# Earlier issue of three accumulating mask transfers, and one wait per batch, in a cross-attention and routed-FFN kernel

### Which function is being tuned?

```python
# x, ctx: (4, 512, 512) f32; mask: (4, 1, 512) f32; gate_w: (1251, 512); vector_pool: (1250, 33, 512)
def xattn(input, weight, bias):            # per batch, fp8 e4m3 quantise and dequantise by the tensor's amax
    return jnp.einsum('bmk,bkn->bmn', fp8_qdq(input), fp8_qdq(weight)) + bias
def ffn(x, gate_w, gate_b, vector_pool):
    max_idx = jnp.argmax(jnp.einsum('bsh,vh->bsv', x, gate_w) + gate_b, axis=-1)
    replacement = vector_pool[jnp.minimum(max_idx, 1249), 16]
    return jnp.where((max_idx == 1250)[..., None], x, replacement)
x = x + xattn(layernorm(x), ctx, mask)     # the mask is the bias, broadcast over the 512 rows of a batch
x = x + ffn(layernorm(x), gate_w, gate_b, vector_pool)
```

### Which lines change?

The transfers of the masks of batches 0, 1 and 2 are issued behind the z tiles 10 and 11 on GpSimd, each with waits for its own z tiles. The mask of batch 3 keeps its place. VectorE waits for a batch's mask ahead of the first product's addition of that batch, and no longer for all of them ahead of step 0. The arithmetic is the same.

```diff
             def add_mask(b):
-                if b == 0:
-                    pool.wait_ge(st_done, NT)
-                    pool.wait_ge(z_done, NT - len(POOL_Z))
-                    pool.wait_ge(z_pool_done, len(POOL_Z))
+                pool.wait_ge(z_done, sum(t not in POOL_Z for t in range((b + 1) * TB)))
+                pool.wait_ge(z_pool_done, sum(t in POOL_Z for t in range((b + 1) * TB)))
                 pool.dma_start(x_sb[:, b * TB:(b + 1) * TB, :],
                                mask[b:b + 1, 0:1, :].to_broadcast([P, TB, D]), accum_op=ALU.add).then_inc(masked[b], 16)
...
             for t in POOL_Z:
                 if t % TC in (0, 2):
                     if t == NT - TC:
+                        for b in range(B - 1):
+                            add_mask(b)
                         shift(0, slice(0, 1), w0_shifted)
...
             quantise_first(1)
-            add_mask(0)
             gate_rest(0)
-            add_mask(1)
             quantise_first(3)
             coefficients2(0, 0)
             gate_rest(1)
-            add_mask(2)
             add_mask(3)
...
             def add_product(n):
+                if n % TB == 0 and n:
+                    dve.wait_ge(masked[n // TB], 16)
                 dve.wait_ge(prod_done, n + 1)
...
             dve.wait_ge(bias_set, 1)
-            for b in range(1, B):
-                dve.wait_ge(masked[b], 16)
```

### Where does the old version spend its time?

One profiled execution on the slowest core, in us unless ns is written; L12 is line 12 of the kernel. 1 busy time (PEld: TensorE's weight loads), 2 busy tenths in 40 slices (PEclk: granted clock), 3 DMA queues, 4 the chain that ended last, 5 costly groups with the idle time before them and its releaser, 6 DMA issues.

```text
span 203.5 us, 2413 instructions
## 1 busy us (share of the span) xinstructions
PE 142.2 (70%) x811; PEld 82.9 (41%) x811; DVE 157.9 (78%) x264; ACT 69.8 (34%) x96; POOL 133.4 (66%) x165
## 2 busy tenths in 40 slices
PE   0000002645467949799999999999999999999900
PEld 0000002544123434446646646656556566455500
DVE  2499999899957956998898898898997684773551
ACT  2202307885427163323623433343222214021000
POOL 2515633889459877789898889889898436244440
PEclk9999999965555999999999999999999999999995
DMA  6999995003992992101302302203203131133033
GB/s 226 333 384 394 387 388 167 0 0 54 140 202 43 143 196 51 39 13 54 105 30 73 106 16 89 89 17 103 65 38 108 52 103 52 55 103 103 14 141 103
DMA packets 11529, 24.31 MB, mean 119 GB/s; under 512 B 795, under 2 KB 1051, under 8 KB 11518
## 3 DMA queue, kind: packets, MB, share of 16 engines
q1 hardware_dynamic: 8126, 15.79, 21.4%
q0 software_dynamic: 3392, 8.39, 19.8%
HBM read 19.98 MB, written 4.19 MB: 119 GB/s over the span
## 4 chain that ended last, share of the span: by engine, by line
PE 51%; DMA 22%; DVE 10%; POOL 8%; SPq 5%; issue 2%; ACT 1%; DVEq 0%; POOLq 0%
PE scores L852 14%; PE scores L853 14%; PE scores L854 14%; DMA x_sb<-in_mask_Bx1xS_ff 13%; DMA ctx_sb<-in_ctx 7%; PE prod L839 5%; PE trans L845 3%; SPq L267 3%; POOL qw L326 2%; POOL val L332 2%; DMA z<-in_L_ffn_vector_pool,pool_row 2%; DVE idx L801 1%; POOL wlo L312 1%; PE trans L833 1%; SPq L275 1%
## 5 line engine op out<-in xcount | busy, mean ns | idle before, releaser
L852 PE MATMUL scores<-whi,z2lo 128*128 128x512 f16 (+1 forms) x192 | 65.6, 341 | 2.0 <-DVE z2lo L608 2.0
L853 PE MATMUL scores<-wlo,z2hi 128*128 128x512 f16 (+1 forms) x192 | 65.5, 341 | 0.0
L854 PE MATMUL scores<-whi,z2hi 128*128 128x512 f16 (+1 forms) x192 | 65.4, 340 | 0.0
L411 POOL DMA_INDIRECT z<-in_L_ffn_vector_pool,pool_row x16 | 18.9, 1182 | 26.9 <-DVE pool_row L803 22.4
L608 DVE SCALAR_TENSOR_TENSOR z2lo<-trans,z2hi 128x512 f16<-128x512 f32 x16 | 11.0, 689 | 22.0 <-ACT z2hi L475 22.0
L466 ACT COPY qxT<-trans 128x512 bf16<-128x512 bf16 x16 | 9.4, 585 | 51.2 <-PE trans L833 51.2
L852 PEld LDWEIGHTS scores<-whi,z2lo 128*128 128x128 f16 x192 | 18.7, 98 | 17.2 <-DVE z2lo L608 3.0
L854 PEld LDWEIGHTS scores<-whi,z2hi 128*128 128x128 f16 x192 | 18.7, 97 | 15.5 <-issue 0.3
L853 PEld LDWEIGHTS scores<-wlo,z2hi 128*128 128x128 f16 x192 | 18.8, 98 | 13.6 <-issue 0.2
L867 PE MATMUL prod<-ident,spread 128*128 128x128 f32 x2 | 0.9, 462 | 33.4 <-DVE spread L630 33.4
L801 DVE FIND_INDEX8 idx<-top,sums 128x8 uint32<-128x1251 f32 x16 | 23.3, 1454 | 0.0
(11 more groups left out here) (80 smaller groups left out, 234.4 us busy)
## 6 DMA issues: line engine op xcount, KB each, us to landing
ctx_sb<-in_ctx SPq DMA_DIRECT2D x4, 1024.0 KB, 13.7
x_sb<-in_mask_Bx1xS_ff POOLq DMA_DIRECT2D x4, 1024.0 KB, 11.6
out<-x_sb SPq DMA_DIRECT2D x15, 256.0 KB, 2.0
x_sb<-in_x SPq DMA_DIRECT2D x3, 1024.0 KB, 14.8
gate_sb<-in_L_ffn_gate_w SPq DMA_DIRECT2D x1, 1280.0 KB, 15.5
x_sb<-in_x SPq DMA_DIRECT2D x2, 512.0 KB, 3.7
gate_sb<-in_L_ffn_gate_w SPq DMA_DIRECT2D x1, 1024.0 KB, 14.8
gb<-in_L_ffn_gate_b SPq DMA_DIRECT2D x1, 625.5 KB, 11.8
```

Source lines behind the costliest of these rows:

```text
L411: pool.indirect_dma_start(out=z2[:, j, :], out_offset=None, in_=pool_rows, in_offset=bass.IndirectOffsetOnAxis(ap=pool_row[:, j:j + 1], ax ...
L852: pe.matmul(dst, z2lo[:, par, k, :], whi[:, k, lo:hi], start=k == 0, stop=False)
L853: pe.matmul(dst, z2hi[:, par, k, :], wlo[:, k, lo:hi], start=False, stop=False)
L854: last = pe.matmul(dst, z2hi[:, par, k, :], whi[:, k, lo:hi], start=False, stop=k == KT - 1)
```

### How long did it take before?

| what | value |
|---|---|
| time, median of 3 runs | 206.47 us |
| the profiled execution's own time | 205.33 us |
| its span | 203.5 us |
| TensorE (PE) busy | 142.2 us, 70% |
| VectorE (DVE) busy | 157.9 us, 78% |
| GpSimd (POOL) busy | 133.4 us, 66% |
| ScalarE (ACT) busy | 69.8 us, 34% |
| mask transfers, issue to landing, median | 11.6 us, 1024 KB each |
| share of the DMA engines, 28 to 29 us | 1.05, at 387 GB/s |
| share of the DMA engines, 33 to 34 us | 0.23, at 76 GB/s |
| share of the DMA engines, 50 to 51 us | 1.11, at 154 GB/s |

### Faster or slower?

Faster: a run takes 1.5% less time than it did.

The changed kernel takes 202.68 us (median of 4 runs, 202.13 to 203.55); the kernel before, measured beside it, 206.44 us. The ratio is 0.985, with a 95% interval of 0.9806 to 0.9893. The profiled execution took 202.13 us with a span of 200.3 us, 3.2 us shorter than the span before.

What follows compares the result with a forecast made beforehand. Before TensorE becomes the limit, two chains set the pace: scaling and quantising to the first product, and the wait for masks ending the opening. Sum: 206.47 - 4.5 + 2.3 = 204.2 us, range 201.8 to 207.0 us.

Steps and rivals of the forecast that it cites:

- first gain: Before the first product: VectorE's small step ends about 1.4 us sooner, first addition skips 1.16 us mask wait; together 2.6 us.
- second gain: Ahead of the first maximum: VectorE's wait for all masks goes, TensorE's z2lo wait follows; 1.9 us reaching the end.
- loss of 2.3 us: End of the loads: masks share DMA engines with the last gate transfers, delaying gate weights and first product; 2.3 us.
- a little of the second issue: VectorE's small step at 47.26 us: part of its 1.4 us earlier end, beside the mask issue's 1.07 us delay.
- with no slack: Gate weight transposes at 34.31 us start as the last gate transfer lands, so scale and first product follow any delay.

### Why was the prediction right in its time and wrong in two of its steps?

The prediction was 204.2 us (201.8 to 207.0), and faster; the kernel took 202.68 us. The sum was a first gain of 2.6 us, a second of 1.9 us, and a loss of 2.3 us. Two of the three terms failed, in opposite directions, so that the sum came near is luck. Below, times are counted from the start of VectorE's last maximum of ctx (a step towards the scale of ctx), which lies ahead of the first mask's issue, so that what differs ahead of it cancels.

**The main cause: the masks left the chain to the first product. Right.** I expected 2.6 us from two things: VectorE's small step beside GpSimd's low gate weights ends sooner, and the first addition of a product waits for no mask. Measured, the small step went from 4.10 to 2.53 us, the wait from 1.16 us to nothing, and the first addition comes 2.81 us earlier (31.33 to 28.52 us). At z2lo of the first tile (the low half of the operand from which TensorE computes that tile's scores; tiles are counted from 0), 2.33 us are left of the 2.81 us, since the second product then waits for its own operand; the span's end moves by 2.36 us (177.03 to 174.67 us). The three early issues with the old waits took 202.76 us: they are the whole of the change's effect.

The three masks share in it. With the first mask's issue alone put back, the step took 3.71 us, 0.33 us of wait returned, and z2lo of the first tile came 1.20 us later and the end 0.96 us (203.57 us, 0.9 us more than the changed kernel). The other 1.13 us of the 2.33 us stayed, and they belong to the second and third mask: in the kernel before, the second was issued while the first was still on its way, and without it the first addition started 9.70 us behind the first mask's issue in place of 10.91 us, and the step was 0.39 us shorter. I had counted of this only "a little of the second issue".

The small step is held while GpSimd works: in the changed kernel it starts at 46.42 us of the span, GpSimd's subtraction ends at 48.80 us and the step at 48.95 us; with no GpSimd beside it such a step on twice the elements lasts 0.43 us. The Trainium skill's page "SBUF — State Buffer", section "SBUF: two separate sides", says that VectorE in some modes and GpSimd take a shared port pair as an exclusive lock for a whole instruction, whoever starts first, the other blocking. The traces agree that one waits for the end of the other, 0.43 us against 1.26 to 4.10 us. Who comes first is less clear: in the kernel before, the step starts at 47.26 us, ahead of the subtraction (47.96 us) but behind the mask's issue (46.89 us), and it is held until the subtraction ends at 51.05 us. That the issue holds it first is not shown by a run.

**The second gain of 1.9 us: the wait went, the gain did not arrive. Wrong.** I took VectorE's 1.9 us wait for all masks ahead of the first maximum of scores, and TensorE's 2.0 us wait for the z2lo behind it, and wrote that the gain reaches the end. The first maximum did come 4.00 us earlier (52.58 to 48.58 us), 2.33 us of it from the first gain and 1.67 us from the wait. But the time from the first maximum to z2lo of tile 2 grew from 6.29 to 7.91 us, 1.62 us, since VectorE's two small steps there now fall beside GpSimd's subtractions and last 1.48 and 1.26 us in place of 0.68 and 0.43 us. That is the same hold as in the first gain, met again. From z2lo of tile 0 to that of tile 2 the changed kernel takes 21.13 us and the kernel before 21.18 us, and behind that point the two run alike (118.2 us each): the term of 1.9 us measured 0.05 us in the traces. With late issues and only the waits relaxed, that stretch took 21.22 us. Its median of 205.25 us against 206.0 us is nevertheless a little faster (ratio 0.9956, 0.9926 to 0.9986), which one trace does not explain. When the two small steps were moved behind z2lo of tile 2 (on top of eight extra matmuls on TensorE), they lasted 0.68 and 0.43 us and that z2lo came 1.94 us earlier, which shows that the two steps were what made it late (it does not part the hold from their own length); but the next tile's quantised values then came late, TensorE waited 2.24 us for them, and the kernel took 204.38 us. So behind the second gain a second chain stands close to the first.

**A slow clock beside it, not foreseen and nearly free.** TensorE's granted clock fell to 0.50 from 71 to 74 us in the changed kernel, behind a wait of 2.27 us; before, it stayed at 1.00 behind a wait of 2.85 us. The stretch from z2lo of tile 0 to that of tile 2 took 20.83 to 20.84 us in three traces where the first maximum waited for no mask and the clock stayed at 1.00 (one of them with eight extra matmuls in that wait, 202.56 us). So the slow clock cost 0.3 us, and the second gain would have been 0.35 us without it (21.18 - 20.83).

**The loss of 2.3 us by shared DMA engines: it did not come. Wrong.** I had the gate weights land later because mask packets run among the last loads, and the first product with them, "with no slack". Both halves failed. From 28 to 30 us the DMA engines still moved 389 GB/s, and TensorE's transposes of the gate weights started 6.63 us behind the last maximum of ctx, against 7.84 us before (6.86 us with late issues and relaxed waits; 6.65 to 7.91 us in five other kernels with early issues, in one of which the masks had all landed by then). No delay can be seen in that scatter. And there was slack: with the gate weights at 6.63 us and at 7.91 us, the first addition of a product stood at 28.52 us both times. The path to it runs through the maxima of ctx and z, GpSimd's and ScalarE's work on z and the scale of x, and in these traces not through the gate weights; a landing 1.3 us later cost nothing. What one of 2.3 us costs, no run shows.

That packets share the engines was sound for another place: with the first two masks issued at 12 and 21 us, amid the loads, and the third at 28 us behind them, the rate fell to 263 GB/s for 24 us, the last maximum of ctx came 16.4 us later and the kernel took 217.94 us. The Trainium skill's page "DMA: Bandwidth & Descriptors", section "Queues, rings and completion order", says that a DMA engine goes round between its queues packet by packet. That run agrees in kind, with a steady 258 to 269 GB/s in each part of the 24 us; how long a turn is can't be read from it.

So 4.5 - 2.3 = 2.2 us came near the 2.36 us of the traces because the second gain, wrongly counted, and the loss, wrongly feared, nearly cancel. The median fell by 3.8 us beside its first comparison (206.44 us), and by 3.2 us (206.0 to 202.76 us) where the early issues ran with the old waits. The 0.84 us that the two profiled executions differ ahead of the common point are part of such a difference. They are not shown to belong to the change: that point lies at 26.47 and 25.93 us with late issues, and at 25.37 to 26.72 us in five traces with the early ones. Why the medians fell by 0.9 to 1.4 us more than the aligned traces was not found.

### What carries over to other kernels?

An issue on GpSimd cost more here by what it delayed and held beside it than by its own time: place it in an idle stretch, behind the bulk of the loads and ahead of the chain. Before a delay is added to a sum, look for two traces in which that transfer lands at different times: if what follows starts at the same time in both, the delay is not on the path. Before a removed wait is added to a sum, write down which instructions slide earlier and what runs on the neighbouring engine at that time. And align two traces at a point that the change can't reach before reading off a gain.

### What was not expected of the hardware?

- Accumulating transfers amid plain loads cut the DMA rate from 398 to 263 GB/s at the same busy share (1.04 and 1.09), and three of them moved the last load of ctx by some 16 us; the same three issued at 26 to 30 us delayed no load that mattered.
- The granted clock fell behind waits of 2.24, 2.27 and 2.60 us in three kernels and stayed at 1.00 in the same place behind waits of 2.85, 2.94 and 2.98 us in three others, none of them with extra matmuls; a longer wait just ahead did not mean a fall here.
- Small VectorE steps on 16-bit data lasted 0.43 or 1.26 us for the same elements, by what GpSimd did beside them.
